# A decoder block on eight cores: the first token tile quantised one block earlier, weight scales loaded by column pieces, and one weight load moved back

**Profiler page.** The page is one execution under the profiler, slowest core; times in us unless marked ns, Lnnn a source line. Parts: engine busy times, 40 slices in busy tenths (PEclk is TensorE's granted clock), DMA queues, the critical chain, the costliest instruction groups (busy, mean ns, idle before and its releaser), DMA issues. The chain is left out here.

```text
span 225.7 us, 5124 instructions; the slowest of 8 cores (222.0 to 225.7 us)
## 1 busy us (share of the span) xinstructions
PE 193.0 (86%) x1914; PEld 144.8 (64%) x1914; DVE 172.7 (77%) x466; ACT 129.6 (57%) x278; POOL 98.8 (44%) x135
## 2 busy tenths in 40 slices
PE   7889978999999797878999899588665699979982
PEld 3478756897798586667988667485233569535540
DVE  2677667789987689698569698946549999679973
ACT  2466375787777788968567934302474110748850
POOL 2610477928767578696434020010232311257622
PEclk9999999999999999996999999969999559999999
DMA  5999999976427999999300000000660000000112
GB/s 127 310 267 287 270 221 338 257 196 188 155 52 262 172 257 183 289 223 255 99 3 0 4 0 3 0 0 7 148 154 0 1 3 0 0 0 9 41 46 93
DMA packets 17296, 27.76 MB, mean 123 GB/s; under 512 B 927, under 2 KB 10297, under 8 KB 17145
## 3 DMA queue, kind: packets, MB, share of 16 engines
q1 hardware_dynamic: 16841, 26.79, 44.2%
q10 hardware_dynamic: 432, 0.66, 1.1%
HBM read 26.30 MB, written 1.14 MB: 122 GB/s over the span
## 5 line engine op out<-in xcount | busy, mean ns | idle before, releaser
L761 ACT ACTIVATE prob<-masked,negmax 128x128 f32<-128x128 f32 x64 | 25.8, 456 | 11.0 <-DVE negmax L925 10.9
L453 POOL TENSOR_TENSOR kv_s<-kv_f,kv_s 128x576 f16<-128x576 f32 x16 | 20.5, 1281 | 24.0 <-ACT kv_s L776 23.7
L573 PE MATMUL g_ps<-kv_s,toep 128*128 128x288 f16 (+3 forms) x128 | 29.4, 246 | 1.5 <-DVE qk L839 0.9
L574 PE MATMUL g_ps<-kv_s,toep 128*128 128x288 f16 (+3 forms) x128 | 28.9, 246 | 0.0
L575 PE MATMUL g_ps<-kv_s,toep 128*128 128x288 f16 (+3 forms) x128 | 27.0, 245 | 0.0
L769 ACT CAST pT_hi<-t_ps 128x384 f16<-128x384 f32 x32 | 15.4, 482 | 18.5 <-PE t_ps L626 17.9
L1148 POOL TENSOR_TENSOR up<-up,gate 128x512 f32<-128x512 f32 (+1 forms) x12 | 14.9, 1250 | 22.4 <-ACT gate L1348 22.4
L925 DVE CUSTOM_DVE_ANT_0 masked<-s_ps,mask_f 128x128 f32<-128x128 f32 x64 | 19.0, 352 | 4.7 <-PE s_ps L616 4.7
L954 DVE TENSOR_REDUCE w_max<-w_rows 128x2 f32<-128x1024 f32 (+1 forms) x15 | 19.8, 1317 | 2.2 <-DMA w_rows<-in_w 2.2
L513 PE MATMUL g_ps<-xT,wqkv 128*128 128x256 f16 x64 | 17.5, 273 | 3.3 <-DVE xT L836 2.9
L931 DVE TENSOR_TENSOR pT_lo<-t_ps,pT_hi 128x384 f16<-128x384 f32 x32 | 17.6, 549 | 3.2 <-ACT pT_hi L769 3.1
(11 more groups left out here) (232 smaller groups left out, 572.3 us busy)
## 6 DMA issues: line engine op xcount, KB each, us to landing
toep<-taps_split SPq DMA_DIRECT2D x16, 512.0 KB, 8.0
w_rows<-in_w SPq DMA_DIRECT2D x11, 512.0 KB, 5.0
w_rows<-in_w SPq DMA_DIRECT2D x4, 704.0 KB, 15.1
c_in<-in_ctxr SPq DMA_DIRECT2D x4, 384.0 KB, 11.3
s_b<-w_scales SPq DMA_DIRECT2D x1, 1408.0 KB, 9.0
y<-in_wqT SPq DMA_DIRECT2D x2, 512.0 KB, 7.0
y<-in_wkT SPq DMA_DIRECT2D x1, 1024.0 KB, 10.5
y<-in_wvT SPq DMA_DIRECT2D x1, 1024.0 KB, 13.2
```

The lines of the kernel that those rows point to most:

```text
L453: nc.gpsimd.tensor_tensor(low, kv_f[:].rearrange("p n c -> p (n c)"), high, ALU.subtract).then_inc(kv_low, 1)
L573: nc.tensor.matmul(dst, th[:, 0, cols], kv[:, 0, 0:(LT - d) * YW], start=d == 0, stop=False)
L574: nc.tensor.matmul(dst, th[:, 0, cols], kv[:, 1, 0:(LT - d) * YW], start=False, stop=False)
L761: ins = nc.scalar.activation(prob[s % 2][:, at:at + w], masked[s % 2][:, at:at + w], ACT.Exp, bias=negmax[:, s % 2, t:t + 1], scale=-1.0)
```

**Starting point.**

| quantity | value |
|---|---|
| time before, median of 3 runs | 227.16 us (226.41 to 229.61) |
| the profiled execution's own time | 227.49 us |
| its span, slowest core (core 5) | 225.7 us |
| spans of the eight cores | 222.0 to 225.7 us |
| PE (TensorE) busy | 193.0 us, 86% |
| DVE (VectorE) busy | 172.7 us, 77% |
| ACT (ScalarE) busy | 129.6 us, 57% |
| POOL (GpSimd) busy | 98.8 us, 44% |
| second block's first instructions | at 158.97 us of the span |

**Computes.**

```python
x = x + attention(layernorm(x), q_w, k_w, v_w, o_w)          # 16 heads, causal softmax
x = x + xattn(ctx, ctx, layernorm(x), ssm_kernel, D, 8)      # kv = k_i * v_j, causal convolution, sum over i with q_i
x = x + ffn(layernorm(x), w_gate_up, w_down)

def _quant_dequant(v, axis):
    scale = jnp.maximum(jnp.max(jnp.abs(v), axis=axis, keepdims=True) / 127.0, 1e-8)
    return jnp.clip(jnp.round(v / scale), -127.0, 127.0) * scale

def ffn(x, w_gate_up, w_down):                               # (2*1408, 512), (512, 1408)
    gate_up = einsum('bsh,oh->bso', quant(x), quant(w_gate_up))
    gate, up = gate_up[..., :1408], gate_up[..., 1408:]
    h = silu(gate) * up
    return einsum('bsi,oi->bso', quant(h), quant(w_down))
```

**Patch.** Five things change. Tile 0's tokens are centred (ScalarE, step 31), scaled (VectorE, step 33, by the new function `scale_tokens`), rounded (ScalarE, step 34), turned (TensorE, a new job "R" in step 35) and copied out (ScalarE) in the first block; its buffers are now kept over both blocks. The normalisation factors of tiles 0 and 1 are computed by GpSimd in the first block. The scales of gate and up come as six loads, two for each of the three column pieces, each pair with a semaphore of its own; the scales of the down projection come last with another. The first weight rows (`load_rows(0)`) and the first two Toeplitz blocks are loaded ahead of the output weights `woT`. The splitting of `woT` begins in step 5 instead of step 4.

```diff
-WO_STEP = 4
+WO_STEP = 5
...
     jobs[STEPS].append(("T",))
+    jobs[STEPS + 3].append(("R",))
...
+def scale_tokens(nc, keep, r, x_c, count, xc_done, rstd3_done, rstd_count, amax_done, vmax_done, vrec_done):
+
+    c = slice(r, r + 1)
+    sx, rstd3, amax, vmax, v_rec, x_mul = (keep[n][:, c] for n in ("sx", "rstd3", "amax", "vmax", "v_rec", "x_mul"))
+    nc.vector.wait_ge(xc_done, count)
+    nc.vector.tensor_reduce(amax, x_c[:], AX_X, ALU.max, apply_absolute_value=True).then_inc(amax_done, 1)
+    nc.vector.wait_ge(amax_done, count)
+    if rstd_count:
+        nc.vector.wait_ge(rstd3_done, rstd_count)
+    nc.vector.tensor_scalar(vmax, amax, rstd3, QMAX * EPS_Q, ALU.mult, ALU.max).then_inc(vmax_done, 1)
+    nc.vector.wait_ge(vmax_done, count)
+    nc.vector.tensor_scalar(sx, vmax, 1.0 / QMAX, None, ALU.mult)
+    nc.vector.reciprocal(v_rec, vmax).then_inc(vrec_done, 1)
+    nc.vector.wait_ge(vrec_done, count)
+    return nc.vector.tensor_scalar(x_mul, rstd3, v_rec, -QMAX, ALU.mult, ALU.mult)
...
             sp.dma_start(tapd, tap_s).then_inc(taps_stored, 16)
-            load_weights(3, woT)
+            load_rows(0)
             sp.wait_ge(taps_stored, 16)
             load_toep(0)
-            load_rows(0)
             load_toep(1)
+            load_weights(3, woT)
             load_rows(1)
...
+                if s == MIX_STEPS[1] + 3:
+                    token_norm(0)
+            token_norm(1)
...
+                if name == "R":
+                    pe.wait_ge(xt_done, 1)
+                    for t in range(DT):
+                        mm = nc.tensor.transpose(bank[:].bitcast(F16)[:, t * P:(t + 1) * P], low_halves(x_c0[:, t * P:(t + 1) * P]), eye_h[:])
...
+                if name == "R":
+                    ins = nc.scalar.activation(xiT0[:], bank[:].bitcast(F16)[:, 0:D].rearrange("p (t c) -> p t c", t=DT), ACT.Copy, bias=-HALF)
...
+            def center_tokens():
+                act.wait_ge(mv3_done, 1)
+                nc.scalar.activation(x_c0[:], x_sb[:, 0], ACT.Identity, bias=mv3[:, 0, 0:1], scale=-1.0).then_inc(xc_done, 1)
+
+            def round_tokens():
+                act.wait_ge(xmul_done, 1)
+                nc.scalar.activation(x_c0[:], x_c0[:], ACT.Copy, bias=ROUND, scale=keep["x_mul"][:, 0:1]).then_inc(xt_done, 1)
...
+                if s == STEPS - 1:
+                    center_tokens()
+                if s == STEPS + 2:
+                    round_tokens()
...
+                if s == STEPS + 1:
+                    scale_tokens(nc, keep, 0, x_c0, 1, xc_done, rstd3_done, 1, *scale_sems).then_inc(xmul_done, 1)
...
             sp.wait_ge(keep["scales_stored"], 32)
-            for dst, n0, n1 in ((s1_b, 0, N_W1), (s2_b, N_W1, N_W1 + DT)):
-                sp.dma_start(dst[:], sd[n0:n1].rearrange("n p -> (n p)").unsqueeze(0).broadcast_to([P, (n1 - n0) * P])).then_inc(scales_in, 16)
+            for c, (at, w) in enumerate(CH):
+                for side in range(2):
+                    col = side * I_FF + at
+                    sp.dma_start(s1_b[:, col:col + w], sd[col // P:(col + w) // P].rearrange("n p -> (n p)").unsqueeze(0).broadcast_to([P, w])).then_inc(scales_in[c], 16)
+            sp.dma_start(s2_b[:], sd[N_W1:N_W1 + DT].rearrange("n p -> (n p)").unsqueeze(0).broadcast_to([P, D])).then_inc(down_scales_in, 16)
...
-            token_norm(0)
-            token_norm(1)
...
-            tokens_turned(0)
             gate_up(0, 0)
...
             attended_high()
-            center(0)
-            round_tokens(0)
             center(1)
-            tokens_out(0)
             normalise(0)
...
                 dve.wait_ge(gate_full, k + 1)
+                if r == 0:
+                    dve.wait_ge(scales_in[c], 32)
...
                 dve.wait_ge(d_full, r + 1)
+                if r == 0:
+                    dve.wait_ge(down_scales_in, 16)
...
             attended_low()
-            token_scale(0)
             first_residual(0)
             first_residual(1)
             token_scale(1)
-            dve.wait_ge(scales_in, 32)
             scaled(0, 0)
```

More of the change, by code:

```diff
@@ L120, in on_act @@
 def on_act(job):
-    return job[0] in ("C", "T", "N") or job[0] == "W" and (job[1] + job[2]) % 2 == 0
+    return job[0] in ("C", "T", "N", "R") or job[0] == "W" and (job[1] + job[2]) % 2 == 0
 def windows(rows, step, n, d0, nd, width):
@@ L188, in decoder @@
             wo_hi=sb("wo_hi", [P, DT, D], F16), wo_lo=sb("wo_lo", [P, DT, D], F16), att1=sb("att1", [P, TT, D], F32),
-            sx=sb("sx", [P, B * TT], F32), st3=sb("st3", [P, B * TT, 6], F32), mv3=sb("mv3", [P, B * TT, 2], F32),
+            sx=sb("sx", [P, B * TT], F32), x_c0=sb("x_c0", [P, D], F32), xiT0=sb("xiT0", [P, DT, P], BF16),
+            **{n: sb(n, [P, B * TT], F32) for n in ("var3", "rstd3", "amax", "vmax", "v_rec", "x_mul")},
+            st3=sb("st3", [P, B * TT, 6], F32), mv3=sb("mv3", [P, B * TT, 2], F32),
             scales_stored=top.enter_context(nc.semaphore("scales_stored")),
@@ L255, in first_half @@
     s1_row, s2_row = sb("s1_row", [N_W1, P], F32), sb("s2_row", [DT, P], F32)
-    st3, mv3 = keep["st3"], keep["mv3"]
+    st3, mv3, x_c0, xiT0, var3, rstd3 = (keep[n] for n in ("st3", "mv3", "x_c0", "xiT0", "var3", "rstd3"))
     qT = [c_in[m][:, 0:MIX_HEADS * LT] for m in range(TT)]
@@ L293, in first_half @@
                          "st3_done"))
+    mv3_done, var3_done, rstd3_done, xc_done, xmul_done, xt_done = (
+        sem(n) for n in ("mv3_done", "var3_done", "rstd3_done", "xc_done", "xmul_done", "xt_done"))
+    scale_sems = [sem(n) for n in ("amax_done", "vmax_done", "vrec_done")]
     near_done = sem("near_done")
@@ L472, in query_norm, with token_norm @@
                 nc.gpsimd.tensor_tensor(shift[:], mean_n[:], rstd[:], ALU.mult).then_inc(shift2_done, 1)
+            def token_norm(m):
+                c = slice(m, m + 1)
+                pool.wait_ge(mv3_done, m + 1)
+                nc.gpsimd.tensor_tensor(var3[:, c], mv3[:, m, 1:2], eps[:, 0:1], ALU.add).then_inc(var3_done, 1)
+                pool.wait_ge(var3_done, m + 1)
+                nc.gpsimd.tensor_tensor(rstd3[:, c], var3[:, c], half_neg[:, 0:1], ALU.pow).then_inc(rstd3_done, 1)
             for b in range(B):
@@ L904, in mixed_stats @@
                 dve.wait_ge(st3_done, m + 1)
-                nc.vector.bn_aggr(mv3[:, m], st3[:, m])
+                nc.vector.bn_aggr(mv3[:, m], st3[:, m]).then_inc(mv3_done, 1)
             def value_bias(g):
@@ L1060, in second_half @@
     prod = [sb(f"prod{p}", [P, LT // TILES_AT_ONCE, HJ, TILES_AT_ONCE, P], F32) for p in range(TT)]
-    var3, rstd3, amax, vmax, v_rec, x_mul = (sb(n + "b", [P, TILES], F32) for n in ("var3", "rstd3", "amax", "vmax", "v_rec", "x_mul"))
-    x_c = [sb(f"x_c{r}", [P, D], F32) for r in range(TILES - 1)] + x_q[:1]
-    xiT = [sb(f"xiT{r}", [P, DT, P], BF16) for r in range(B * TT)]
+    var3, rstd3, x_mul = (keep[n] for n in ("var3", "rstd3", "x_mul"))
+    x_c = [keep["x_c0"]] + [sb(f"x_c{r}", [P, D], F32) for r in range(1, TILES - 1)] + x_q[:1]
+    xiT = [keep["xiT0"]] + [sb(f"xiT{r}", [P, DT, P], BF16) for r in range(1, TILES)]
     gate = [sb(f"gate{p}", [P, I_FF], F32) for p in range(2)]
@@ L1078, in second_half @@
     output_bank = lambda m: (up_ps, gate_ps)[m][1]
-    scales_in, consts_set = sem("scales_in"), sem("consts2_set")
+    scales_in, down_scales_in, consts_set = [sem(f"scales_in{c}") for c in range(len(CH))], sem("down_scales_in"), sem("consts2_set")
     a_full, ah_done, al_done, x1_done = (sem(n) for n in ("a_full", "ah_done", "al_done", "x1_done"))
@@ L1135, in token_norm @@
             def token_norm(r):
-                if r >= TT:
-                    pool.wait_ge(mv3_done, r - TT + 1)
+                pool.wait_ge(mv3_done, r - TT + 1)
                 nc.gpsimd.tensor_tensor(var3[:, r:r + 1], mv3[:, r, 1:2], eps[:, 0:1], ALU.add).then_inc(var3_done, 1)
-                pool.wait_ge(var3_done, r + 1)
+                pool.wait_ge(var3_done, r - TT + 1)
                 nc.gpsimd.tensor_tensor(rstd3[:, r:r + 1], var3[:, r:r + 1], half_neg[:, 0:1], ALU.pow).then_inc(rstd3_done, 1)
@@ L1215, in tokens_turned @@
             def tokens_turned(r):
-                pe.wait_ge(xt_done, r + 1)
+                pe.wait_ge(xt_done, r)
                 if r == TT:
@@ L1220, in tokens_turned @@
                 elif r > TT:
-                    pe.wait_ge(xiT_done, r)
+                    pe.wait_ge(xiT_done, r - 1)
                 for t in range(DT):
@@ L1227, in gate_up @@
                 at, w = CH[c]
-                if c == 0:
-                    pe.wait_ge(xiT_done, r + 1)
+                if c == 0 and r > 0:
+                    pe.wait_ge(xiT_done, r)
                 k = piece(r, c)
@@ L1336, in round_tokens @@
             def round_tokens(r):
-                act.wait_ge(xmul_done, r + 1)
+                act.wait_ge(xmul_done, r)
```

(3 more changed lines are left out.)

**Effect.** The kernel now needs 1.1% more time.

The changed kernel took 229.47 us (median of 20 runs, 228.06 to 232.21) against 227.17 us of the kernel before in the same rounds: a ratio of 1.0108 with a 95% interval of 1.0082 to 1.0135, 2.3 us longer by the medians. Forecast were 225.0 us, 221.8 at the lowest and 227.8 at the highest. Some executions of every kernel fall into a slower state, and the ratios, and the times given for the experiments unless said otherwise, leave those out.

The account below looks back on a forecast made before the run. The prediction took the second block's first rescale to be held by the weight-scale load. From 227.2 us it subtracted 3.0, added 1.6 and subtracted 0.8, giving 225.0 us, between 221.8 and 227.8 us.

Parts of the forecast that it names:

- two gains set against it: Second block's start and load order: 3.0 us saved by earlier query products, 0.8 us by earlier loads.
- adverse case: Scale pieces share one queue, the first landing hardly sooner than the whole; only 1.6 us added work remains: 228.8 us.
- the delay of the first block's end: End of first block: 1.4 us of scale work ahead of the attention tiles' split, about 0.2 us for TensorE's extra turns.
- the scale pieces land early and the query products start at 8.3 us: Second block: first 512 KB lands 4 to 5 us in; ScalarE's query copy then limits, products start at 8.3 us.
- 3.0 us for that: Second block's start: query products begin 8.3 us into the block instead of 11.3 us, saving 3.0 us.
- one chain of VectorE and TensorE: Second block after the query products start: one chain of both engines follows the 3.0 us saving.
- 0.8 us from the earlier loads: VectorE's waits for weight rows: earlier loads return at most 1.5 us, of which 0.8 us was taken.

**Why the prediction was wrong.**

**The main cause.** The change made the kernel slower because the scale work of tile 0, 1.4 us of VectorE, stands at the end of the first block in front of the split that TensorE waits for, and the second block returns nothing for it: it took 61.16 us on the mean of the eight cores, and 61.10 us with nothing changed but the loading of the scales by pieces. That kernel ran in the time of the kernel before. The end of the first block, from the last low half of the probabilities to the first scale load, grew from 5.36 us to 6.93 us on six cores and to 8.41 and 8.66 us on two. With only the scale work moved two steps sooner, into idle time of VectorE, it took 5.6 us on all eight cores, and the ratio to the kernel before fell from 1.0108 (1.0082 to 1.0135) to 1.0028 (0.9979 to 1.0077). The prediction had this cost in its sum; what it got wrong are the two gains set against it, 3.0 us and 0.8 us. Without them its sum gives 228.8 us, near the measured 229.47 us. That is also the figure of its adverse case, but the reason given there, that the pieces would land hardly sooner than the whole, is not what happened.

**Right: the delay of the first block's end.** The prediction gave it 1.6 us, on the ground that the early output product waits for that split; 1.56 us were measured on six cores. Not foreseen was what the longer wait can do to TensorE: on 12 of 48 profiled cores of kernels with the scale work at this place the stretch took 8.4 to 8.7 us, and on these twelve alone the granted clock fell to half in it. On core 0 of the changed kernel the granted clock was 0.50 from 160.4 to 163.8 us, while the output product ran.

**Right: the scale pieces land early and the query products start at 8.3 us.** The prediction took tile 0's work out of the second block and let ScalarE's copy of the turned queries be the next limit. The pieces landed 3.7 us after their issue (the whole load 9.0 us on the slowest core of before, 6.5 us on another), and the products started at 8.25 to 8.27 us into the second block on every core, on core 3 after a wait of 0.35 us for that copy.

**Wrong: 3.0 us for that.** This is the step that turned the sign. The sum counted the gain from a start of the products at 11.26 us, after a wait of 2.68 us for the scale load, which was the slowest core of one profiled execution. On the other seven cores of that very execution the products started between 8.89 and 11.00 us, on three of them at 8.89 to 8.91 us, where VectorE waited at most 0.28 us for the load. Against those the step is worth 0.64 us. Loading the scales by pieces, with nothing else changed, took the time of the kernel before (ratio 1.0019, 0.9959 to 1.0078): the wait of 2.68 us was real, but it did not set the usual time.

**Wrong: that what follows is one chain of VectorE and TensorE, which carries the gain to the end.** Of the 0.64 us nothing arrived, because TensorE's clock fell. With tile 0's turning and VectorE's scale work gone, TensorE was busy for only 1.79 us in the 4.15 us around its waits (2.90 of 4.20 us before), and its granted clock then fell to half. That lighter stretch is not the whole cause: with the scale work moved sooner TensorE had the same 1.80 us of work in it, and the clock fell there on four of eight cores only, while it fell on all 40 profiled cores with the scale work at the end of the first block and no filler. This points to the longer wait ahead of the second block as a part of it; how the two add up is not shown.

The next gate and up products took 2.73 us instead of 1.9 us, VectorE stood idle 0.17 us for them, and GpSimd's hidden product came first: the second group of query products took 3.95 to 4.78 us instead of the 2.87 us of those cores of before whose load came in time. The second block ended at 61.10 to 61.30 us, against 60.35 us on the one core of before whose clock stayed up through the whole block (the other two with an early start took 61.79 and 62.00 us, their clock fell some 27 us into the block). Ten filler products that kept TensorE's clock up gave 2.87 us for that group on seven cores and blocks of 59.7 us on two; on five the clock fell 28 us into the block instead and took it back. Where the clock never fell the 0.64 us did arrive: 59.70 and 59.72 us with the fillers, against 60.32 to 60.35 us on that core of before and on four with the scales by pieces alone. So the chain of the prediction holds at a constant clock, and one fall (61.35 against 59.70 us) costs more than the step is worth.

The Trainium skill, "SBUF — State Buffer", section "Who interferes with whom", says that a VectorE instruction with two inputs in SBUF contends with a GpSimd instruction that reads SBUF, and that the order of issue decides which of them waits. The traces agree in kind: the products kept 0.95 us when VectorE started within 0.05 us of GpSimd, and took 1.66 us when GpSimd was 0.43 us ahead. They agree less in how long the loser is held: in the kernel before, GpSimd's pair took 5.29 us beside a row of VectorE products, while with GpSimd delayed it got in after a single one.

**Wrong: 0.8 us from the earlier loads.** Step 0 did start 1.1 us sooner on average, but on three cores steps 0 to 8 then took 30.9 to 34.2 us instead of 28.4 to 29.6 us, since the second weight rows came late there (VectorE waited 3.2 us for them on the slowest core). On the mean of the eight cores step 8 came at 68.8 us, before at 68.4 us. The cores of a pair moved less equal amounts: from 24 to 30 us core 0 moved 131 GB/s and core 1 315 GB/s, in the kernel before 228 and 271 GB/s. Part of this is core 0's own queue, which issued its next loads at 24.59 us, core 1's at 21.27 us. The Trainium skill, "HBM Reference", section "Specifications (TRN2)", says that the two cores of a domain share its bandwidth; the traces agree in so far as one core's gain of 44 GB/s stands beside the other's loss of 97; that the sharing is the cause, no run shows. Putting the old order back into the changed kernel gave a ratio of 1.0085 (1.0040 to 1.0131), so the main loss does not lie here; the order alone in the kernel before gave 1.0125 with an interval from 1.0014 to 1.0237.

**What stays open.** The scale work's place accounts for 1.3 us on an ordinary core, and for more where the clock falls; how much of the rest of the measured 2.3 us belongs to the load order is inside the intervals. Why the clock falls on some cores and not on others with the same work was not tried.

**What to carry to other kernels.**

Read the wait that a sum rests on over all cores and not on the slowest alone: here it was 2.68 us on one core and nothing on another of the same execution. Work moved ahead of a barrier is free only in a slot where its engine waits; look for the instruction behind the slot and for who waits for it, and prefer one with a bracketed idle time. A step that makes one engine's part shorter also changes how busy TensorE is and who comes first at a meeting of VectorE and GpSimd, and both can take back more than the step gives.

**What the runs showed of the hardware.**

- TensorE's granted clock fell to half (1.2 GHz) without any idle time over 1.61 us: after 1.79 us of work in 4.15 us, with waits of 1.61 and 0.81 us between its products. The eight gate and up products then took 2.73 us instead of 1.9 us. After the same 1.80 us of work, with a shorter wait ahead of the block, the clock stayed at 2.4 GHz on four of eight cores.
- VectorE's product of 128x1024 took 1.22 us by itself and 2.29 us beside GpSimd's hidden product; in the opposite order VectorE kept 1.22 us, and GpSimd's pair took 5.29 us instead of 3.23 us. A difference of some 0.4 us in start decided which.
- Two cores of a pair moved very unequal amounts while both kept their DMA engines about as busy: from 27 to 30 us core 0 moved 142 GB/s at a busy share of 0.89, core 1 310 GB/s at 0.93. Core 0 then waited 3.2 us for loads that core 1 had in time.
